# Two transformer blocks with windowed attention: edge tokens in score banks of their own, three spare PSUM banks, a new order of uses

### What does this kernel compute?

```python
# both blocks, cut
qkv = windows(layer_norm(x)) @ w_qkv + b_qkv
q, k = rope(q), rope(k)                       # layer 0
attn = einsum(q * hd**-0.5, k)
attn = attn + rel_h[..., :, None] + rel_w[..., None, :]   # layer 1
out = softmax(attn) @ v
x = x + gamma_1 * unwindow(out @ w_proj + b_proj)          # gamma in layer 0
x = x + gamma_2 * (gelu(layer_norm(x) @ w_fc1 + b_fc1) @ w_fc2 + b_fc2)
```

### Which lines change?

- The selector matmul goes. Row 52 (MAX_ROW) of queries and keys, in layer 0 also row 116, now carries the maxima: keys have 1 there, and SyncE's queue writes the transposed maxima into the query row by DMA (two in layer 0, one in layer 1 per image). `scores_T` and the edge products wait for it (row_in).
- `scores` makes 98 queries by 196 main keys twice, 392 columns in one bank; `head_max` is one reduce. Edge queries by edge keys get uses of their own, es0 and es1, six heads each (`edge_scores`), with one reduce each (`edge_max`), and et0 and et1 (`edge_scores_T`) make the transposed edge scores after the maxima, whose exponential ScalarE takes for six heads at once straight into PET. Edge exponentials per head and edge transposes go. In layer 1 the weights of padded keys go through the transpose of maxima and three DMAs per image to WrT, and are multiplied in by two VectorE products (ew0, ew1).
- Spare banks are 5, 6 and 7; a use waits for use n - 3. Outputs have bank 4 alone, emptied in three parts (out0, out1, out2), and each group waits for the part before. The MLP has three hidden banks and its output in bank 3.
- USES and WORK have new numbers, and the order of names within a step is new in places.
- Setup: GpSimd clears first; VectorE normalises the tokens of images 0 and 1 and clears one key buffer; TensorE waits for the identity instead of all constants; constants and loads are split by use; MLP weights of layer 0 are loaded after image 0; layer scales, both layers' MLP weights and MLP bias folds move to steps 2 to 32 (names f0, wa, wb, f1 in the spare banks). Edge tokens are no longer copied by GpSimd (xd).

The core of the diff (indentation cut by one level of the function; the two lines of the table stand for both tables):

```diff
-S_BANK, ST_BANK, O_BANK, MISC = 0, 2, 4, 6
+S_BANK, ST_BANK, O_BANK, MISC, NMISC = 0, 2, 4, 5, 3
...
-     -15, "q2": -11, "k2": -11, "m": -1, "e0": -1, "e1": 0, "o0": 14, "o1": 14, "on": 16, "pr": 19},
...
+     "q1": -16, "k1": -13, "k2": -12, "es1": -5, "m": -3, "et0": 1, "et1": 3, "o0": 14, "o1": 14,
...
-    if n >= 2:
-        s, v = misc_emptied(l, *ORDER[l][n - 2])
+    if n >= NMISC:
+        s, v = misc_emptied(l, *ORDER[l][n - NMISC])
...
+        for i in range(B):
+            p = i % 2
+            if l == 0 and i == 2:
+                sp.wait_ge(S.wf, 1)
+                sp.wait_ge(S.fold_fc1, 1)
+                qkv_loads(sp, 1)
+                mlp_loads(sp, 1)
+            sp.wait_ge(E[l].mT, i + 1)
+            for r in range(1 if l else 2):
+                n = NH if l else PAIRS
+                row = 64 * r + MAX_ROW
+                sp.dma_start(QT[p][row:row + 1, 0:n, :].bitcast(F32),
+                             mT[p][n * r:n * r + n, :].bitcast(F32)).then_inc(row_in[l][p], 16)
+            if l:
+                sp.wait_ge(E[1].wT, i + 1)
+                for r in range(3):
+                    sp.dma_start(WrT[p][NE + r:NE + r + 1, :, :], wT[p][NH * r:NH * r + NH, :])\
+                        .then_inc(weights_in[p], 16)
...
         bank = ps[:, S_BANK + h % 2, :]
-        v.tensor_reduce(mneg[i % 2][:, 0, h:h + 1], bank[:, 0:NM], AX, ALU.max, negate=True)
-        v.tensor_reduce(mneg[i % 2][:, 1, h:h + 1], bank[:, NM:NM + SB], AX, ALU.max, negate=True)\
-            .then_inc(e.mneg, 1)
+        m = max_column(l, h)
+        v.tensor_reduce(mneg[i % 2][0:CH, 0:2, m], bank[0:CH, 0:2 * NM].rearrange("p (t k) -> p t k", t=2),
+                        AX, ALU.max, negate=True).then_inc(e.mneg, 1)
...
+        dve.wait_ge(e.esmm, 2 * i + n + 1)
+        scores = misc(l, f"es{n}", i)[0:EK, 0:PAIRS * EK].rearrange("p (h k) -> p h k", h=PAIRS)
+        if l:
+            v.tensor_reduce(mneg[i % 2][0:EK, 2, PAIRS * n:PAIRS * n + PAIRS], scores, AX, ALU.max, negate=True)\
+                .then_inc(e.mes, 1)
...
+    def edge_weights(i, n):
...
         e = E[1]
...
+        dve.wait_ge(weights_in[i % 2], 16 * 3 * (i // 2 + 1))
+        p = PET[i % 2][32:EK, PAIRS * n:PAIRS * n + PAIRS, :]
+        v.tensor_tensor(p, p, WrT[i % 2][32:EK, PAIRS * n:PAIRS * n + PAIRS, :], ALU.mult).then_inc(e.ew, 1)
...
-    g0 = steps(0)[0]
-    setup = {g0 + 1: lambda: layer_scales(0),
-             g0 + 3: lambda: fc1_weights(0, 0), g0 + 4: lambda: fc1_weights(0, 1),
-             g0 + 5: lambda: fc1_biases(0), g0 + 6: lambda: layer_scales(1),
-             g0 + 11: lambda: spread_biases(1), g0 + 12: lambda: fc1_weights(1, 0),
-             g0 + 13: lambda: fc1_weights(1, 1), g0 + 14: lambda: qkv_biases(1), g0 + 15: lambda: fc1_biases(1),
-             NH * B - 9: lambda: qkv_weights(1)}
+    setup = {-29: constants, -25: lambda: v_biases(0, ps[:, 3, :]), -23: lambda: virtual_values(0),
+             -18: virtual_keys,
+             2: lambda: layer_scales(0), 4: lambda: fc1_weights(0, 0), 6: lambda: fc1_weights(0, 1),
+             8: lambda: layer_scales(1), 23: lambda: spread_biases(1), 30: lambda: fc1_weights(1, 0),
+             32: lambda: fc1_weights(1, 1), NH * B - 9: lambda: qkv_weights(1)}
...
+    normalised_tokens(dve, v.tensor_scalar, E[0], NA, 0)
     qkv_weights(0)
-    constants()
-    virtual_values(0)
-    qkv_biases(0)
+    sine_sign()
+    qk_biases(0, ps[:, 2, :])
...
-    def output(l, i, part):
-        e = E[l]
-        act.wait_ge(e.ave, GROUPS * i + (2, 3)[part])
-        if i >= 1 and part == 0:
+    def output(l, i, k):
+        e = E[l]
+        act.wait_ge(e.ave, GROUPS * i + k + 1)
+        if i >= 1 and k == 0:
             act.wait_ge(e.oTmm, 2 * i)
-        if part == 0:
-            copy(OT[:, 0:2, :], ps[:, O_BANK, :].rearrange("p (k t) -> p k t", k=2)).then_inc(e.ot, 1)
-        else:
-            copy(OT[:, 2, :], ps[:, O_BANK + 1, 0:NT]).then_inc(e.ot, 1)
+        copy(OT[:, k, :], ps[:, O_BANK, 0:NT]).then_inc(e.ot, 1)
...
-    def edge_exp(l, i, h):
...
-        a.activation(PE_[p][:, h, :], ps[:, S_BANK + h % 2, 2 * NM:2 * NM + EK], ACT.Exp,
-                     bias=mneg[p][:, 1, h:h + 1]).then_inc(e.eexp, 1)
+        copy(mT[p][:], misc(l, "m", i)[0:NH, 0:NT]).then_inc(e.mT, 1)
+        if l:
+            if i >= 2:
+                act.wait_ge(weights_in[p], 16 * 3 * (i // 2))
+            copy(wT[p][:], misc(l, "m", i)[0:3 * NH, NT + E0:NT + 128]).then_inc(e.wT, 1)
...
-        act.wait_ge(e.eTmm, 2 * i + n + 1)
+        act.wait_ge(e.etmm, 2 * i + n + 1)
...
-        src = misc(l, f"e{n}", i)[:, 0:128 * (m1 - m0)].rearrange("p (m q) -> p m q", q=128)
-        copy(PET[p][:, m0:m1, :], src[:, :, E0:128]).then_inc(e.pet, 1)
+        a.activation(PET[p][0:EK, PAIRS * n:PAIRS * n + PAIRS, :],
+                     misc(l, f"et{n}", i)[0:EK, 0:PAIRS * NE].rearrange("p (h q) -> p h q", h=PAIRS), ACT.Exp)\
+            .then_inc(e.pet, 1)
...
+            pe.wait_ge(e.mneg, n - 1)
         q = query(l, i, h)
-        bank = ps[:, S_BANK + h % 2, :]
-        mm(bank[:, 0:NM], q[:, 0:128], KM[p][:, h, 0:NM], start=True, stop=True)
-        mm(bank[:, NM:NM + SB], q[:, 128:NT], KM[p][:, h, :], start=True, stop=True).then_inc(e.smm, 1)
+        for t in range(2):
+            last = mm(ps[0:CH, S_BANK + h % 2, NM * t:NM * t + NM], q[:, CH * t:CH * t + CH], KM[p][:, h, 0:NM],
+                      start=True, stop=True)
+        last.then_inc(e.smm, 1)
+    def edge_scores(l, i, n):
+        e, p = E[l], i % 2
+        for u in KQ_ENGINE[l]:
+            pe.wait_ge(*misc_emptied(l, u, i))
+        wait_misc_free(pe, l, f"es{n}", i)
+        w = 1 if l else 2
+        for h in range(PAIRS * n, PAIRS * n + PAIRS, w):
+            at = EK * (h - PAIRS * n)
+            last = mm(misc(l, f"es{n}", i)[0:EK, at:at + EK * w], query(l, i, h)[:, NM - NV:NT],
+                      KM[p][:, h:h + w, NM:NK], start=True, stop=True)
+        last.then_inc(e.esmm, 1)
+    def edge_scores_T(l, i, n):
+        e, p = E[l], i % 2
+        pe.wait_ge(row_in[l][p], 16 * (1 if l else 2) * (i // 2 + 1))
+        wait_misc_free(pe, l, f"et{n}", i)
+        for h in range(PAIRS * n, PAIRS * n + PAIRS):
+            at = NE * (h - PAIRS * n)
+            last = mm(misc(l, f"et{n}", i)[0:EK, at:at + NE], KM[p][:, h, NM:NK], query(l, i, h)[:, NM:NT],
+                      start=True, stop=True)
+        last.then_inc(e.etmm, 1)
     def transpose_maxima(l, i):
         e = E[l]
         pe.wait_ge(e.mneg, NH * (i + 1))
+        pe.wait_ge(e.mes, 2 * (i + 1))
         wait_misc_free(pe, l, "m", i)
+        bank, m = misc(l, "m", i), mneg[i % 2]
+        T(bank[:, NM - NV:NT], m[0:EK, 2, :], ident[0:EK, 0:EK])
         for t in range(2):
-            last = T(misc(l, "m", i)[:, 128 * t:128 * t + 128], mneg[i % 2][:, t, :], ident[:])
+            last = T(bank[:, CH * t:CH * t + CH], m[0:CH, t, :], ident[0:CH, 0:CH])
+        if l:
+            pe.wait_ge(e.rmul, i + 1)
+            last = T(bank[:, NT:NT + 128], m[:, 3, :], ident[:])
...
-    def transpose_edges(l, i, n):
...
     def scores_T(l, i, h):
...
         if h == 0:
-            pe.wait_ge(e.mT, i + 1)
+            pe.wait_ge(row_in[l][p], 16 * (1 if l else 2) * (i // 2 + 1))
...
         for c in range(2):
             o = ps[0:CH, ST_BANK + h % 2, NM * c:NM * c + NM]
-            mm(o, KM[p][:, h, CH * c:CH * c + CH], q[:, 0:NM], start=True, stop=False)
-            last = mm(o, sel[:, h, :], mT[p][:, 0:NM], start=False, stop=True)
+            last = mm(o, KM[p][:, h, CH * c:CH * c + CH], q[:, 0:NM], start=True, stop=True)
...
     def weighted_values(l, i, k):
...
-            pe.wait_ge(e.pet, 2 * i + 2)
-        if i >= 1 and k in (0, 2):
-            pe.wait_ge(e.ot, 2 * i - (k == 0))
-        block_o = ps[:, O_BANK + k // 2, NT * (k % 2):NT * (k % 2) + NT]
+        if k < 2:
+            pe.wait_ge(e.ew if l else e.pet, 2 * i + k + 1)
+        group = GROUPS * i + k
+        if group:
+            pe.wait_ge(e.ot, group)
+        block_o = ps[:, O_BANK, 0:NT]
...
             n = 3 * i + j
-            if n >= 4:
-                pe.wait_ge(m.gelu, 2 * (n - 3))
+            if n >= 3:
+                pe.wait_ge(m.gelu, 2 * (n - 2))
...
-                last = split_product(ps[:, n % 4, NT * (k % 2):NT * (k % 2) + NT],
+                last = split_product(ps[:, n % 3, NT * (k % 2):NT * (k % 2) + NT],
...
-    pe.wait_ge(c_in, N_CONST)
-    pe.wait_ge(wq_in[0], N_WQ)
-    fold_qkv(0)
+    fold_qkv(0, 0, 2 * C, ps[:, 2, :])
+    fold_qkv(0, 2 * C, C, ps[:, 3, :])
+    pe.wait_ge(id_in, 16)
```

More of the change, by code:

```diff
@@ L169, in build @@
         ready_setup = sem("ready_setup")
-        S = events("setup", "cleared lnb fold_qkv fold_fc1 wq wf b_qkv b_fc1 scales bare bareT")
+        S = events("setup", "cleared lnb fold_qkv fold_fc1 wq wf b_qk b_v b_fc1 scales bare bareT")
         phase = sem("phase")
@@ L222, in uses_due @@
         def uses_due(l, g):
```

(19 more changed lines are left out.)

273 lines of the change are left out of this document (135 added, 138 removed), and 21 rows, old and new, of tables (USES, WORK).

### Where does the old version spend its time?

How to read it: one execution, slowest core, us unless ns; L and a number is a source line. 1 busy time by engine, 2 the same in 40 slices (tenths; PEclk the granted TensorE clock), 3 DMA queues, 4 the chain that set the end, 5 groups by cost and what they waited for, 6 DMA issues and landing times.

```text
span 692.8 us, 13444 instructions
## 1 busy us (share of the span) xinstructions
PE 567.0 (82%) x4758; PEld 501.4 (72%) x4758; DVE 435.1 (63%) x1239; ACT 355.8 (51%) x864; POOL 183.1 (26%) x291
## 2 busy tenths in 40 slices
PE   0759689888889986799986887979797979978996
PEld 0538578888878865698965666867676868868995
DVE  3348899889888555454629768484848484434540
ACT  0001457556556652344456777575757578653331
POOL 3640445235511012322414304040404000011221
PEclk9976899999999997899998999898988999999999
DMA  8260000000000000000000000000000000000101
GB/s 215 58 176 1 0 2 2 1 3 1 1 2 1 3 1 1 0 2 1 1 1 0 1 1 1 1 1 1 1 2 0 2 1 1 3 1 8 29 24 34
DMA packets 10161, 10.19 MB, mean 15 GB/s; under 512 B 2960, under 2 KB 8560, under 8 KB 10096
## 3 DMA queue, kind: packets, MB, share of 16 engines
q1 hardware_dynamic: 8368, 6.53, 3.6%
q10 hardware_dynamic: 1728, 2.81, 1.5%
HBM read 7.76 MB, written 1.57 MB: 13 GB/s over the span
## 4 chain that ended last, share of the span: by engine, by line
PE 49%; DVE 16%; issue 14%; ACT 9%; SPq 6%; POOL 4%; DMA 1%; ACTq 0%; DVEq 0%; POOLq 0%
PE ps L1082 9%; PE ps L1321 5%; PE ps L1216 5%; PE ps L1145 5%; SPq L345 4%; ACT KM L773 3%; PE ps L1198 3%; PE ps L1199 3%; PE ps L1250 3%; PE ps L1161 3%; PE ps L1129 3%; DVE raw L566 2%; PE ps L1162 2%; DVE mneg L614 2%; DVE mneg L613 2%
## 5 line engine op out<-in xcount | busy, mean ns | idle before, releaser
L834 ACT ACTIVATE PTb<-ps 98x392 f32<-98x392 f32 x192 | 94.5, 497 | 80.6 <-PE ps L1199 79.9
L613 DVE TENSOR_REDUCE mneg<-ps 128x1 f32<-128x196 f32 x192 | 68.6, 357 | 69.5 <-PE ps L1162 67.3
L1198 PE MATMUL ps<-QT,KM 128*98 128x196 f32 x384 | 100.6, 298 | 0.5 <-ACT PTb L834 0.4
L1199 PE MATMUL ps<-mT,sel 128*98 128x196 f32 x384 | 85.5, 259 | 0.0
L1082 PE MATMUL ps<-WQ,XH 128*128 128x384 f32 (+2 forms) x320 | 71.6, 334 | 11.6 <-DVE XH L478 11.6
L614 DVE TENSOR_REDUCE mneg<-ps 128x1 f32<-128x260 f32 x192 | 80.3, 418 | 0.0
L866 ACT ACTIVATE PE<-ps,mneg 128x64 f32<-128x64 f32 x192 | 60.0, 313 | 27.7 <-DVE mneg L614 27.2
L1161 PE MATMUL ps<-KM,QT 128*128 128x196 f32 x192 | 60.9, 317 | 15.3 <-ACT PE L866 13.5
L1082 PE MATMUL ps<-QT,WF 128*128 128x256 f32 x480 | 65.4, 297 | 6.1 <-DVE QT L478 6.1
L1082 PEld LDWEIGHTS ps<-QT,WF 128*128 128x128 f32 x480 | 62.3, 201 | 7.8 <-DVE QT L478 7.4
L304 POOL TENSOR_SCALAR xn<-X,mva,rstda 128x192 f32<-128x192 f32 x64 | 66.9, 1058 | 1.7
(11 more groups left out here) (154 smaller groups left out, 1176.0 us busy)
## 6 DMA issues: line engine op xcount, KB each, us to landing
X<-in_x SPq DMA_DIRECT2D x8, 94.5 KB
out<-OT SPq DMA_DIRECT2D x8, 94.5 KB
W<-in_w ACTq DMA_DIRECT2D x1, 576.0 KB, 7.5
W<-in_w SPq DMA_DIRECT2D x1, 576.0 KB, 5.9
raw<-in_w ACTq DMA_DIRECT2D x1, 384.0 KB, 5.0
raw<-in_w ACTq DMA_DIRECT2D x2, 192.0 KB, 5.8
raw<-in_w SPq DMA_DIRECT2D x1, 384.0 KB, 4.5
raw<-in_w SPq DMA_DIRECT2D x2, 192.0 KB, 5.0
```

The costliest lines, as they stand in the source:

```text
L613: v.tensor_reduce(mneg[i % 2][:, 0, h:h + 1], bank[:, 0:NM], AX, ALU.max, negate=True)
L834: a.activation(PT[:, n % (2 * GROUP), :], ps[0:CH, ST_BANK + h % 2, 0:2 * NM], ACT.Exp).then_inc(e.pexp, 1)
L1198: mm(o, KM[p][:, h, CH * c:CH * c + CH], q[:, 0:NM], start=True, stop=False)
L1199: last = mm(o, sel[:, h, :], mT[p][:, 0:NM], start=False, stop=True)
```

### What were the times without the change?

| what | us |
|---|---|
| median of 3 runs | 692.68 |
| lowest and highest of them | 686.63, 694.47 |
| the profiled execution's own time | 694.7 |
| its span, first to last instruction | 692.8 |
| PE busy in the span | 567.0 (82%) |
| DVE busy | 435.1 (63%) |
| ACT busy | 355.8 (51%) |
| POOL busy | 183.1 (26%) |
| mean granted TensorE clock (1.0 is full) | 0.936 |

### Did it help?

The edit saved 6.5% of the run time.

| | us | ratio to before |
|---|---|---|
| before, median of 4 runs | 692.36 (686.63 to 694.47) | |
| after, median of 4 runs | 647.62 (644.90 to 648.72) | 0.9355 [0.9308, 0.9403] |
| predicted | 613.2 (585 to 648) | 0.885 |
| the profiled execution of after | 648.72, span 646.6 | |

A forecast was written before the change was run, and what follows sets the result against it. VectorE was taken to bound layer 0, no engine layer 1 (waits, TensorE late), and a chain of waits the start. Savings 30.5 + 9.9 + 41.1 = 81.5 from 692.8 give 611.3, plus 1.9 outside the span: 613.2 us, range 585 to 648.

The forecast's parts named there:

- The start, minus 30.5: From the beginning to layer 0's first row maximum: 37 us for 67.5, ends 34 and 47.
- An image is then 23.6 - 0.9 - 1.7 = 21.0: Layer 0, us per image: 0.9 net less from reduces and edge work, 1.7 from half the idle time.
- TensorE's MLP folds lie beside VectorE: Layer 0, images 0 and 1: moved folds, 6.2 us each, are hidden; without that cover up to 12 us.
- The last 50.0 becomes 43.5: Layer 0's last stretch before the first GELU, in us; TensorE sets the pace and loses 2.2 per image.
- the single output bank, 0: Waiting for the copy of the group before costs nothing; up to 0.5 x 48 = 24 us where ScalarE is late.
- MLP of layer 0 with layer 1's first image, 0: First GELU to layer 1's first row maximum: stays 106.3 us despite three hidden banks; 23 us more as the end.
- Layer 1, minus 41.1: Layer 1's images take 28.0 us for 34.2; ends minus 20 and minus 62.
- The bank term: Layer 1: TensorE's waits before transposes for spare banks still being read go, 3.8 us per image.
- the bias matmuls: Layer 1: the 24 bias matmuls per image go, at 0.09 us each, 2.2 us per image.
- The added hop, 0: Maxima's DMA into the query row: 4.7 us, just covered by 5.3 (layer 0) and 4.7 (layer 1); else up to 2 x 16.
- the slower rival: The maxima's hop takes 12 us instead of 4.7, behind queued row copies and loads: 725 us; chance 5%.
- The clock, 640: Rival: with less for TensorE to do, layer 0 gets low-clock stretches, 27 us more, so 640; chance 8%.

The follow-up runs named there:

- e1: Kernel after, with layer 0's statistics two steps earlier and GpSimd's token normalisation three steps earlier, ahead of the residual bias: 634.69 us, ratio 0.917.
- e8: e1 with layer 1's MLP bias fold cut to one block of six: 628.43 us, ratio 0.9076.
- e3: Kernel after, with VectorE instead of GpSimd normalising the tokens of all eight images of layer 0, not only two: 633.94 us, ratio 0.9184.
- e5: e1 with layer 0's two DMAs of the maxima into rows 52 and 116 made one: 632.27 us, ratio 0.9122.
- e6: e1 with two spare banks instead of three, all orders kept: 673.27 us, ratio 0.976.
- e2: Kernel after, with only layer 0's residual bias moved behind the normalisation on GpSimd (xb 13 to 16): 643.71 us, ratio 0.9322.
- e10: e9 with VectorE also normalising the tokens of all eight images in layer 0, as in e3: 626.22 us, ratio 0.9122.
- e9: e5 with layer 1's use v01 (transposes of the values' copy into a spare bank) one step later, at -23: 617.35 us, ratio 0.9002.
- e7: e1 with every transposed-score matmul made twice, 24 more per image, to stand for the removed bias matmuls: 640.25 us, ratio 0.9299.

### Why was the prediction right and where it was wrong?

The time lies in the stated range by 0.4 us, and the profiled execution, 648.72, lies outside. That is luck: none of the rivals that held the range open names the chain that cost layer 0 its time.

- **"The start, minus 30.5"**: right, 38.4 for 37.
- **"An image is then 23.6 - 0.9 - 1.7 = 21.0"**: this is the step that failed. Its parts hold: the reduce of 392 columns is listed with 0.559 us (0.54 forecast), VectorE's work is 18.9, and with the chain out of the way an image takes 20.6 (e1). What it left out is that the new table shortens the cover of the statistics chain from six steps to four while every step becomes shorter too: 7.0 us of cover for a chain of 8.3. Not one of the rivals named it. In the profiled executions layer 0 takes 214.8 us in after and 193.1 in e1, so up to **21.7 of the 34.7 us** are this chain, with the clock that falls after it. That is the upper end: these are after's slowest execution and e1's fastest, and the medians lie only 12.9 us apart (647.62 and 634.69).
- **"TensorE's MLP folds lie beside VectorE"**: wrong. The three images after the first exponential take 76.8 us in e1, where I had 50.1 + 21.0 = 71.1; the fold is 3.5 of these 5.7 (e8). TensorE is itself 93% busy by the rows in that image, and had no room for it.
- **"The last 50.0 becomes 43.5"**: 52.7 in e1. 2.4 of the 9.2 us is the cut named above. Another 3.9 is a gain that did not come: the first 33.3 us of the stretch were 35.9 in before, 2.6 less where I had 6.5. The rest is the last image's exponentials to the GELU, 19.4 us in e1 and 16.5 in before, at a clock of 0.76 and 1.00. Most of these 2.9 us go with the clock: with nearly the same matmuls (163 to 165) this stretch takes 20.7 to 21.1 us at 0.66 (after, e3, e5, e6), 19.1 to 19.4 at 0.76 or 0.77 (e1, e2, e8, e10) and 18.4 at 0.79 (e9). TensorE also stood 1.0 us there for a copy out of the one output bank, which before does not have, so "the single output bank, 0" may be off by that. Why the clock is lower there was not tried.
- **"MLP of layer 0 with layer 1's first image, 0"**: 97.3 for 106.3, or by the true cut 6.6 us less. The three hidden banks cost nothing, as said: no TensorE wait on a GELU is in the list, and the last MLP, 82.7 for 80.4, took 80.5 in e7 at before's clock of 0.98 (0.95 in after). That layer 1's first steps in this stage gain as all of layer 1 does, I had left out.
- **"Layer 1, minus 41.1"**: minus 35.2, the image 28.1 for 28.0. Of the missing 5.9 us, 4.6 lie in the last two images (46.6 for 42.0). The bank term held (3.8 forecast, 3.8 by e6); the bias matmuls were too dear (2.2 for about 1.3 by e7), so some 1 us of the 6.1 per image has another source, which no run names. TensorE's waits for XH are down to 0.8 per image from 1.8, still above the 0.5 that I had given as a sign; those for VE are gone and V has 0.2:

```profile
DVE mneg L659 <- PE ps L1216: 10.5, 13, 2.0
DVE V L565 <- PE ps L1288: 7.0, 4, 2.1
...
PE ps L1216 <- DVE mneg L659: 4.9, 4, 1.2
PE ps L1301 <- DVE XH L525: 3.3, 4, 0.8
```

  (404.7 to 517.3; the earlier trace rows has the first over all of layer 1, 52.8, where after has 22.3.) The second row is the wait that e9 takes away.
- **"The added hop, 0"**: from the start of the last maximum to the first product with the row:

```profile
168.27 0.57 DVE L659 TENSOR_REDUCE mneg<-ps 98x2 f32<-98x392 f32 x1 [0.43 <-PE ps L1216]
...
169.68 0.37 ACT L840 ACTIVATE mT<-ps 12x256 fp32r<-12x256 f32 x1 [2.16 <-PE ps L1252]
...
170.08 1.36 SPq L396 DMA_DIRECT2D QT<-mT  x2
...
172.67 0.42 PE L1269 MATMUL ps<-QT,KM 128*98 128x196 f32 x2 [1.06 <-DMA QT<-mT]
```

  4.4 us for my 4.7. But TensorE was there 1.06 us earlier, so the cover was 3.3 us and not 5.3. It waits for the row in nearly every image, 14 times and 11.6 us in all, and once more for 2.3 us before the last image's edge products. I had 0 with up to 2 per image as the end, and had named this wait as a sign of being wrong. It costs little, as e5 shows. The 2.0 us that the prediction takes from the Trainium skill are given there for transfers issued by GpSimd, and SyncE issues these; from the first issue to the product it is 2.6 us here, with two issues of 0.68 in it. The 12-us hop of the slower rival did not come.
- **"The clock, 640"**: the stretches did move into layer 0, as that rival says, but as an effect of one long wait and not of less work. Without the wait the full images are at 1.00 (e1, e9).

The 613.2 us forecast are within reach: e9, five numbers of the tables and one DMA away from after, measured 617.35. The mechanisms that I counted are there. What I did not do is look at the slack that the change gives up.

### What carries over to other kernels?

When a table of steps or any hand-made order changes, list each chain that crosses engines and count its cover anew, in microseconds at the new pace: steps between its first instruction and the one that waits, times the new time of a step, against the chain's length in the trace. A faster kernel has less cover for the same chain. And work may be called hidden beside an engine only if the engine that does it has idle time in that stage.
